# Norm sums in halves, mask and softmax scale as matmuls, second biases inside the expert scaling, first image's rows in the eighth bank

### Which function is being tuned?

```python
x = x + gelu(layer_norm(merge(selective_scan(group_norm(x)))))   # 4 directions, 16 states each
t = to_tokens(x)                                                 # 1024 tokens x 384
s = (q @ k.T) * 384 ** -0.5                                      # of layer_norm(t)
t = t + softmax(where(causal, s, -inf)) @ v
g = renormalised top 2 of softmax(layer_norm(t) @ gate_w + gate_b)        # 4 experts
t = t + sum_e g[e] * (gelu(layer_norm(t) @ w1[e] + b1[e]) @ w2[e] + b2[e])
# scan: h = h * exp(dt * A) + dt * u * B;  y = sum over states of h * C;  plus sum(Ds) * u
```

### Which lines change?

- The sums over channels of each norm are made by halves in different places of the slots, and the squares, the root and the scaling of the norm behind the scan move to other places.
- The causal mask is added to the scores by a matmul of the identity with `tri`, instead of by VectorE; the probabilities are divided by their sum where they are turned, by a matmul with a diagonal of the inverses, instead of by VectorE before a transpose.
- The second biases are no longer added by six matmuls and six additions per image, but within the scaling of each expert's output, which is three instructions instead of one; they lie in their own buffer, loaded once.
- `acc`'s first term, Ds times u, is written by ScalarE for images 1 to 3.
- In image 0, the next direction's rows go to bank 7 (`PO`) instead of bank 2, their copies one window earlier; both halves of the step sizes are taken in one window, from banks 7 and 2, and the two low-part copies one window later.

```diff
+            def scan_squares(b):
+                act.wait_ge(acc_turned, b * CT + CT)
                 for s in range(NH):
+                    act.activation(half(tmp, s), half(x1, s), ACT.Square).then_inc(ln_sq, 1)
...
+            def start_sum(b, j):
+                act.wait_ge(u_ready, b * CT + (j + 1))
+                act.wait_ge(acc_turned, (b - 1) * CT + (j + 1))
+                act.activation(acc[:, j, :], u[:, j, :], ACT.Copy, scale=dsum[:, j:j + 1]).then_inc(acc_init, 1)
...
             def copy_rows(b, k, s):
-                act.wait_ge(row_full, rows_use(b, k, s) + 1)
-                act.activation(xd[:, part], banks(RB), ACT.Copy)
-                act.activation(bcs[:, k % 2, part], banks(RB), ACT.Copy).then_inc(split_step, 1)
+                if from_first(b, k):
+                    act.wait_ge(first_full, first_use(b, k, s) + 1)
+                else:
+                    act.wait_ge(row_full, rows_use(b, k, s) + 1)
+                rows = banks(PO if from_first(b, k) else RB)
+                act.activation(xd[:, part], rows, ACT.Copy)
+                act.activation(bcs[:, k % 2, part], rows, ACT.Copy).then_inc(split_step, 1)
...
             def first_window(b, k, n):
+                if is_int(b, 0):
+                    if rows_at(b, k, n) is not None:
+                        copy_rows(*after, rows_at(b, k, n))
+                    if n - DT_N in range(CT):
+                        step_sizes(*after, n - DT_N, 0, PO)
+                        step_sizes(*after, n - DT_N, 1, RB)
+                    return
...
-                if n - DT_N in range(CT) and is_int(b, 0):
-                    step_sizes(*after, n - DT_N, 0, PO)
             def second_window(b, k, n):
-                if rows_at(b, k, n) is not None:
+                if rows_at(b, k, n) is not None and not is_int(b, 0):
                     copy_rows(*after, rows_at(b, k, n))
...
-                if n - DT_N in range(CT) and is_int(b, 0):
-                    step_sizes(*after, n - DT_N, 1, PO)
+                if is_int(b, 0):
+                    if n == DT_N:
+                        split_middle(*after)
+                    if n == DT_N + 1:
+                        split_last(*after)
...
             def maximum(b, i):
-                dve.tensor_tensor(sc[:, i * P:w], sc[:, i * P:w], tri[:], ALU.add).then_inc(sm_step, 1)
-                dve.wait_ge(sm_step, s0 + (3 * i + 1))
...
             def weights(b, i):
-                dve.tensor_scalar(prob[r][:, 0:w], prob[r][:, 0:w], rinv[:, r:r + 1], None, ALU.mult).then_inc(p_norm, 1)
+                dve.tensor_scalar(diag[:, r, :], ident[:], rinv[:, r:r + 1], None, ALU.mult).then_inc(p_norm, 1)
...
-            def second_biases(b):
-                for i in range(CT * NH):
-                    dve.wait_ge(b2_full, b * (CT * NH) + (i + 1))
-                    t = x1[:, i // NH, (i % NH) * HALF:(i % NH + 1) * HALF]
-                    dve.tensor_tensor(t, t, banks(PY + i % CT), ALU.add).then_inc(b2_add, 1)
...
             def expert_out(b, ec, chunk):
-                dve.tensor_tensor(y, y, tiles(gbc[:]), ALU.mult).then_inc(y_scale, 1)
+                for o in range(CT):
+                    ins = dve.scalar_tensor_tensor(out=y[:, o, :], in0=y[:, o, :], scalar=b2_sb[:, o, ec // NH:ec // NH + 1],
+                                                   in1=gbc[:], op0=ALU.add, op1=ALU.mult)
+                ins.then_inc(y_scale, 1)
...
             def side(b, m, part):            # VectorE
                 if part == 0:
-                    if m == T_NORM:
-                        scan_residual(b)
...
                 if part == 1:
-                    if m == 2:
-                        norm_scale(b * 3, x1)
-                    if m == T_GATE + 2:
-                        gate(b)
...
                 if part == 2:
-                            dve.wait_ge(ln_cent, b * (3 * NH) + NH)
-                            start_sum(b + 1)
+                    if m == 1:
+                        norm_scale(b * 3, x1)
+                    if m == 2:
+                        scan_residual(b)
...
-                    if m == T_GATE + 3:
-                        second_biases(b)
+                    if m == T_GATE + 2:
+                        gate(b)
...
             def make_rows(b, k, s):          # TensorE
+                first = from_first(b, k)
+                if first and s == 0:
+                    pe.wait_ge(dt_read, dt_use(b * K + k, 0, 0))
...
-                    mm = pe.matmul(banks(RB), xpw_sb[:, j, k, :],
+                    mm = pe.matmul(banks(PO if first else RB), xpw_sb[:, j, k, :],
...
             def scores(b, i):
+                pe.matmul(banks(PY, 2)[:, i * P:w], ident[:], tri[:], start=False, stop=True).then_inc(s_full, 1)
...
             def turn(b, i):
-                    mm = pe.transpose(banks(PH, 2)[:, s * P:(s + 1) * P], prob[i % 2][:, s * P:(s + 1) * P], ident[:])
+                    mm = pe.matmul(banks(PH, 2)[:, s * P:(s + 1) * P], prob[i % 2][:, s * P:(s + 1) * P], diag[:, i % 2, :],
+                                   start=True, stop=True)
...
             def side(b, m, part):            # TensorE
+                    if m == T_NORM:                       # part 0
+                        pe.wait_ge(x1_ssm, b * CT + (CT + 1))
+                        norm_mean(PY, x1, 0)
                     if m == T_GATE:
-                        pe.wait_ge(x1_attn, b * TT + TT)
-                        norm_mean(PY, x1)
+                        pe.wait_ge(x1_attn, b * TT + TT // NH)
+                        norm_mean(PY, x1, 0)
                     if m == T_GATE + 2:
-                        gate_scores(b)
+                        gate_scores(b, 0)
...
-                        norm_var(b * 3, tmp)              # part 1, slot 1
+                        norm_var(b * 3, tmp, 0)
+                        norm_mean(PY, x1, 1)              # part 1, slot T_NORM
+                        norm_mean(PY, x1, 1)              # part 1, slot T_GATE
-                        norm_var(b * 3 + 2, spare)        # part 1, slot T_GATE + 1
+                        norm_var(b * 3 + 2, spare, 0)
+                        gate_scores(b, 1)                 # part 1, slot T_GATE + 2
...
+                    if m == T_GATE + 1:                   # part 2
+                        norm_var(b * 3 + 2, spare, 1)
-                    if m == T_GATE + 3:
-                        second_biases(b)
```

More of the change, by code:

```diff
@@ L83, in build @@
         gb_sb = sb("gb_sb", [P, NE])
+        b2_sb = sb("b2_sb", [P, CT, NE])
+        diag = sb("diag", [P, 2, P])
         low_sb = sb("low_sb", [P, NE, NE])
@@ L273, in sums_use, with from_first, first_use @@
             return stat if is_int(b, 0) else x_use(b * K + (GN_K - K), SUM_N + stat)
+        def from_first(b, k):
+            return 0 < b * K + k <= K
+        def first_use(b, k, s):
+            return (b * K + k - 1) * NH + s
         def rows_at(b, k, n):
@@ L294, in count_first_uses @@
                     order.append(("b", k, n + 1, 0))
-                    if rows_at(0, k, n) is not None or sums_at(0, k, n) is not None:
+                    if sums_at(0, k, n) is not None:
                         order.append(("x", k, n))
@@ L359, in experts @@
             def experts(b):
+                sp.wait_ge(q_full, b * TT + TT)
                 for e in range(NE):
@@ L542, in _, with norm_squares @@
             act.wait_ge(b1_full, 16)
-            act.wait_ge(c_mem, 6)
+            act.wait_ge(c_mem, 5)
             act.activation(nega, ch[:, :, ALOG:ALOG + K * N], ACT.Exp).then_inc(c_exp, 1)
-            def norm_squares(c, src, sq, both=False):
+            def scan_squares(b):
+                act.wait_ge(acc_turned, b * CT + CT)
                 for s in range(NH):
-                    act.wait_ge(ln_cent, c * NH + (NH if both else s + 1))
-                    act.activation(half(sq, s), half(src, s), ACT.Square).then_inc(ln_sq, 1)
+                    act.activation(half(tmp, s), half(x1, s), ACT.Square).then_inc(ln_sq, 1)
+            def norm_squares(b, i, sq):
+                for s in range(NH):
+                    act.wait_ge(ln_cent, (b * 2 + i) * NH + (s + 1))
+                    act.activation(half(sq, s), half(xln, s), ACT.Square).then_inc(ln_sq, 1)
+            def start_sum(b, j):
+                act.wait_ge(u_ready, b * CT + (j + 1))
+                act.wait_ge(acc_turned, (b - 1) * CT + (j + 1))
+                act.activation(acc[:, j, :], u[:, j, :], ACT.Copy, scale=dsum[:, j:j + 1]).then_inc(acc_init, 1)
             def norm_rstd(c):
@@ L739, in side @@
                     if m == T_GATE + 1:
-                        norm_squares(b * 3 + 2, xln, spare)
+                        norm_squares(b, 1, spare)
+                    if m == T_GATE + 3:
+                        gate_exp(b)
                 if part == 1:
@@ L746, in side @@
                 if part == 2:
+                    if m == 0 and b + 1 < NB:
```

(69 more changed lines are left out.)

84 lines of the change are left out of this document (44 added, 40 removed).

### What does the profiler show before the change?

One profiled execution on the slowest core, in us unless ns is written; L12 is line 12 of the kernel. 1 busy time (PEld: TensorE's weight loads), 2 busy tenths in 40 slices (PEclk: granted clock), 3 DMA queues, 4 the chain that ended last, 5 costly groups with the idle time before them and its releaser, 6 DMA issues.

```text
span 4461.8 us, 26460 instructions
## 1 busy us (share of the span) xinstructions
PE 3525.3 (79%) x8961; PEld 1635.8 (37%) x9068; DVE 3294.7 (74%) x2096; ACT 2019.8 (45%) x2086; POOL 3082.3 (69%) x1423
## 2 busy tenths in 40 slices
PE   5656555557799998476898989376999997889999
PEld 2222222225334333244443433154343433644444
DVE  6898888889788888989788888898788886210000
ACT  2434244344465656453565656344566554211111
POOL 3787677789788988788789988798799885000000
PEclk8777777778799999778899999687999998989999
DMA  2111111101122233201232332111232231012222
GB/s 81 48 47 43 43 42 53 48 34 59 64 95 94 95 101 104 65 34 59 72 102 93 103 101 95 53 34 55 90 109 95 101 102 65 22 36 78 71 77 71
DMA packets 79295, 316.23 MB, mean 71 GB/s; under 512 B 9116, under 2 KB 16172, under 8 KB 79160
## 3 DMA queue, kind: packets, MB, share of 16 engines
q1 hardware_dynamic: 79160, 314.53, 20.9%
HBM read 306.57 MB, written 7.93 MB: 70 GB/s over the span
## 4 chain that ended last, share of the span: by engine, by line
PE 35%; DVE 28%; POOL 14%; ACT 12%; issue 10%; another core or an unknown queue 0%; DMA 0%; POOLq 0%; SPq 0%; DVEq 0%; ACTq 0%
DVE h L927 16%; PE ps L1428 12%; PE ps L1446 10%; POOL acc L513 7%; POOL h L497 7%; DVE dbu L912 5%; ACT ps L603 4%; PE ps L1176 3%; PE ps L1295 3%; ACT L603 2%; ACT hid L722 2%; DVE dtu L903 1%; ACT L722 1%; PE ps L1218 1%; PE ps L1355 1%
## 5 line engine op out<-in xcount | busy, mean ns | idle before, releaser
L497 POOL TENSOR_TENSOR h<-h,cbc 128x1024 f32<-128x1024 f32 (+1 forms) x768 | 1577.6, 2057 | 542.0 <-DVE h L927 538.3
L927 DVE TENSOR_TENSOR_SCAN h<-ps,dbu 128x1024 f32<-128x1024 f32 x768 | 1755.9, 2286 | 168.4 <-ACT ps L603 140.4
L513 POOL TENSOR_TENSOR acc<-acc,h 128x1024 f32<-128x1024 f32 x620 | 1471.6, 2386 | 123.7 <-DVE h L938 63.1
L603 ACT ACTIVATE ps<-dt,ch 128x1024 f32<-128x1024 f32 x768 | 858.9, 1118 | 1505.7 <-DVE h L927 1503.7
L1446 PE MATMUL ps<-hid,ring 128*128 128x512 f32 x2304 | 1077.3, 610 | 7.6 <-ACT gvar L565 5.4
L1428 PE MATMUL ps<-xln,ring 128*128 128x512 f32 x2304 | 1055.9, 604 | 34.3 <-ACT dt L593 23.7
L912 DVE TENSOR_TENSOR dbu<-dtu,ps 128x1536 f32<-128x1536 f32 (+2 forms) x576 | 898.8, 1560 | 206.6 <-PE ps L1261 174.6
L1428 PEld LDWEIGHTS ps<-xln,ring 128*128 128x128 f32 x2304 | 445.4, 194 | 566.6 <-issue 526.1
L1446 PEld LDWEIGHTS ps<-hid,ring 128*128 128x128 f32 x2304 | 445.7, 195 | 537.2 <-issue 506.0
L722 ACT ACTIVATE hid<-ps,b_sb 128x512 f32<-128x512 f32 x384 | 256.8, 686 | 455.4 <-PE ps L1428 453.7
L1261 PE MATMUL ps<-bcs,sel 128*128 128x512 bf16 (+2 forms) x496 | 191.9, 387 | 328.3 <-DVE dbu L912 225.9
(11 more groups left out here) (129 smaller groups left out, 2240.0 us busy)
## 6 DMA issues: line engine op xcount, KB each, us to landing
ring<-in_wpk SPq DMA_DIRECT2D x192, 768.0 KB, 4.2
cbc<-c_rows SPq DMA_DIRECT2D x256, 512.0 KB, 3.7
spare<-in_x SPq DMA_DIRECT2D x7, 1536.0 KB, 7.9
out<-x SPq DMA_DIRECT2D x4, 1536.0 KB, 6.2
ring<-qk_rows SPq DMA_DIRECT2D x4, 576.0 KB, 6.0
ring<-in_wqkv SPq DMA_DIRECT2D x4, 576.0 KB, 7.0
tmp<-in_gmat SPq DMA_DIRECT2D x4, 448.0 KB, 3.5
u<-in_x SPq DMA_DIRECT2D x1, 1536.0 KB, 7.9
```

The lines of the kernel that those rows point to most:

```text
L497: pool.tensor_tensor(h[:, j, first:], h[:, j, first:], cbc[:, n % 2, first:], ALU.mult).then_inc(hc_done, 1)
L513: pool.tensor_tensor(acc[:, j, :], so_far[:, j, :], h[:, j, :], ALU.add).then_inc(acc_done, count)
L603: act.activation(banks(DA, 2), dt[:, k % 2, j, :], ACT.Exp, scale=nega[:, j, n + k * N:n + k * N + 1]).then_inc(da_done, 1)
L927: dve.tensor_tensor_scan(rev(h[:, j, :], k), rev(banks(DA, 2), k), rev(dbu[:, n % 2, j, :], k), 0.0, ALU.mult, ALU.add).then_inc(scan_done, 1)
```

### What were the times without the change?

| | before |
|---|---|
| median of 3 runs | 4465.66 us (4465.62 to 4466.05) |
| the profiled execution's own time | 4463.97 us |
| its span | 4461.8 us |
| busy: PE / DVE / ACT / POOL | 79% / 74% / 45% / 69% |
| 30 to 860 us (image 0's scan): PE, DVE, ACT, POOL busy | 495.2, 712.2, 333.9, 614.9 us |
| 860 to 960 us (first norms of image 0 beside image 1) | 43.7, 85.9, 41.4, 69.9 us |
| 960 to 1100 us (attention tiles) | 107.1, 132.4, 65.4, 134.2 us |
| 1100 to 1215 us (third norm, gate, second biases) | 88.0, 87.8, 53.0, 83.5 us |
| 1215 to 1810 us (experts) | 547.3, 512.9, 363.2, 519.9 us |
| 3740 to 3920 us (tail: norms and attention) | 132.6, 50.0, 48.1, 9.9 us |
| 3920 to 4462 us (tail: gate, biases, experts) | 525.3, 35.8, 73.3, 0 us |

### What did the forecast say?

The prediction took chains across engines, not one engine, to bound the kernel where the change acts. Its terms, 18 + 18 + 63 + 11 - 5 = 105 us off 4466, gave about 4361, shaded to 4366 us, range 4320 to 4420.

### Did it help?

The edit saved 1.8% of the run time.

| | before | after |
|---|---|---|
| median | 4465.85 us | 4386.78 us (4385.26 to 4387.70) |
| ratio of the times, 95% interval | | 0.9822 (0.9805 to 0.9839) |
| the profiled execution's own time, its span | 4463.97, 4461.8 us | 4386.51, 4384.7 us |
| mean granted TensorE clock, as a share of full speed | 0.875 | 0.884 |

The kernel is 79 us (1.8%) faster. The granted clock is the one that the chip let TensorE run at; its two levels, 1.2 and 2.4 GHz, are 0.5 and 1.00. It is worked out from the traces: a slot goes from the start of its first scan to that of the next slot's, and the tail from the first scan of the last slot to the end of the span.

What follows compares the result with a forecast made beforehand.

Steps and rivals of the forecast that it cites:

- 18 us for the rows: Image 0, 8 row slots: rows in their own bank and copies one window earlier take off about 2.2 us each.
- 18 us for the step sizes: Image 0, 12 step-size slots: both halves under one table drop 2.56 us of loads each, 1.5 us on the path.
- about 21 us per image, 63 us in all: Images 1 to 3: gain from biases removed, three norms split, the gate moved and the first term taken off VectorE.
- about 7: Images 1 to 3: the second biases go altogether from TensorE, for about 7 us per image.
- splitting three norms saves about 3 us each: Images 1 to 3: twelve norm matmuls stand 7.9 us before the scan's B rows; splitting saves about 3 us per norm.
- The moved gate: Images 1 to 3: moving the gate saves about 2 us, within about 21 us per image.
- The scaling in three instructions: Expert scaling, 1.76 us before: three instructions cost an estimated 0.3 us more, 32 times; 5 us let through as loss.
- The tail, forecast 11 us: Tail: the biases' 10.6 us on the chain go, the gate's mean gives 2 us, extra mask matmuls take 2 us.
- The gate's mean by halves: Tail: taking the gate's mean by halves gives 2 us.
- In the attention tiles GpSimd sets the pace: Attention tiles, images 1 to 3: taking the mask and scaling from VectorE brings nothing, as GpSimd sets the pace.
- The strongest way to a slower result: Scalings far over 0.6 us each hold output banks, ScalarE's first terms delay GpSimd's sums: about 4485 us; slower at all 0.06.
- The shading of 5 us: Whole kernel: the summed forecast of about 4361 us raised to 4366 us, as stalls tend to be given back.

### Why was the prediction right, and which of its terms missed?

The forecast was 4366 us, in a range of 4320 to 4420; the kernel took 4386.8 us, 79 us less than before where 105 us were added up and 100 us forecast.

**Main cause.** Three parts carry the gain. The part in image 0 alone, put on the kernel before, took 42.5 us off; the removal of the bias matmuls and additions alone took 28.5 us off, the dearer scaling included; and with the norm sums whole again the changed kernel is 27.8 us slower. Together that is 98.8 us, more than the 79 us measured; with two other parts of the change undone (the mask and scaling by matmul, and the order of the centring) the kernel was 8.1 and 5.3 us faster. Part of what the norm sums in halves gave, and part of what the dearer scaling cost, is TensorE's granted clock and not work moved or saved.

**Image 0, forecast 18 us for the rows and 18 us for the step sizes: right, the rows undersized.** The step-size slots gave 17.9 us. The row slots gave 26.4 us, 3.3 us each where 2.2 us were counted. The 2.19 us idle before the split was not the whole price: VectorE formed the next input only after the split and the scan behind it. Now split and input both fit between two scans that start 3.9 us apart.

**Images 1 to 3, "about 21 us per image, 63 us in all": this step failed.** Slots 0 to 20, of which it spoke, gave 46 us (280.8 to 242.9 in slots 16 to 20, 478.0 to 469.5 in slots 5 to 15, nothing before them). The biases did what was said of them: slots 19 and 20 shrank by 6.9 us per image with the biases alone removed, against "about 7".

The term for the norms, "splitting three norms saves about 3 us each", gave the total that was forecast (27.8 us against 27) by luck. With the sums whole again, slots 0 to 4, where two of the three norms stand, were 0.9 us longer per image and not 6 us. Slots 16 to 20 were 4.3 us longer, for one norm. Its first twelve matmuls took 8.32 us whole, at a granted clock between 0.50 and 0.77, and 5.48 us in halves at 1.00; the twelve behind them 7.92 and 6.62 us. The forecast had priced such a group at 7.9 us and taken the gain for the B rows' place in the queue; it left the clock out. The remaining 2.9 us per image lay in slots 5 to 15, where there is no norm sum: slots 7 and 10 took 33.2 us together with the sums whole and 28.2 us with the halves. The kernel before took 28.2 us for them in image 1 and 33.3 us in images 2 and 3, and the same six matmuls in slot 10 took 2.84 us there at a clock of 1.00 and 5.08 us at 0.55.

The moved gate, "about 2 us", was not tried alone. With the norm sums whole, slots 16 to 20 took 85.3 us, and 86.7 us with only the biases removed from the kernel before, which leaves 1.4 us per image for it and all else that changed there.

The first five slots took 275.1 us before and 275.5 us after, in all three images together, although VectorE lost 4.2 us of first terms in each; with the norm sums whole they took 278.1 us. Two things go with that:

- The centring behind the scan was turned round to go tile by tile, so that it waits for the means of both halves. With it half by half again, the kernel took 4381.5 us, 5.3 us less, but of this 3.1 us lay in the tail; beside a scan the wait mostly turned into one for GpSimd, whose first sums follow the terms that ScalarE now writes. Off VectorE, the first terms were still on the path: one of them, 1.15 us, lies on the chain that ended last in image 1.
- The addition of the residual was moved one window earlier, from the start of slot 3 to the end of slot 2, into a place where GpSimd multiplies and adds without a pause. The same instruction, by shape, cost 1919 ns in the mean before and 2756 ns after. Groups of VectorE's instructions, busy us and mean ns, first before, then after:

```profile
L1002 DVE TENSOR_TENSOR x<-x,spare 128x1024 f32<-128x1024 f32 x12 | 22.4, 1919 | 1.4 <-ACT x L674 1.4
```

```profile
L1036 DVE TENSOR_TENSOR x<-x,spare 128x1024 f32<-128x1024 f32 x12 | 32.4, 2756 | 1.4 <-ACT x L705 1.4
```

That is 10.0 us more over three images. The two traces show the longer instructions; that putting them back would return the time was not tried, and is argued only.

**The scaling in three instructions, forecast 0.3 us each and 5 us in all: the size right, its effect undersized.** Three take 2.07 us where one took 1.76 us. With one instruction (and no second biases) the kernel took 4375.6 us, so they cost 11.2 us. Slot 31 of image 3 grew from 20.6 to 22.6 us although VectorE had only 0.31 us more to do. The other 1.69 us came from TensorE: it sat idle 1.19 us instead of 0.88 us for VectorE, and the twelve matmuls behind that took 7.11 us instead of 5.42 us, as the granted clock fell to 0.63 where it had stayed at 1.00. On the kernel before, the same three instructions went with only 5.5 us in the expert slots; their cost is not the same in every kernel.

**The tail, forecast 11 us: 3.6 us came.** The biases alone gave 12.6 us there, 2 us more than their matmuls. The mask and scaling by matmul cost 5.7 us where 2 us were counted: I had priced the mask matmul and taken a matmul with a diagonal to cost what a transpose costs, and it costs twice as much (1.80 us against 0.89 us for the last tile). The order of the centring cost another 3.1 us. The gate's mean by halves, forecast 2 us, gave 0.5 us (726.6 us, and 727.1 us with the sums whole).

**"In the attention tiles GpSimd sets the pace, so the mask and scaling taken from VectorE bring nothing there": nearly right.** Undone, slots 5 to 15 grew by 0.7 us per image, and the kernel as a whole was 8.1 us faster at 4378.7 us.

**The strongest way to a slower result, three dear scalings and first terms on ScalarE that start GpSimd's sums late, to 4485 us,** did not come. The three instructions do cost more than their own time, but that is 11 us, and not the 120 us that such a result would need. GpSimd's first sums do wait for ScalarE's first terms, but not longer than for VectorE's before: 9.85 us of idle time ahead of them in image 1, and 9.92 us before.

The shading of 5 us was for stalls handed back. The parts measured one by one leave about 6 us (98.8 - 8.1 - 5.3 = 85.4, against 79) that no run here assigns. The residual's 10 us could be in it, which is not shown. But 6 us is also less than the uncertainty of one such comparison: the interval of the measured ratio, 0.9805 to 0.9839, reaches 7.6 us to either side.

### What carries over to other kernels?

Where engines pass a tile round without slack, look for work that sits in the wrong window of the slot: a second bank and one window earlier took 3.3 us out of each row slot, and one pair of table loads for two activations 1.5 us out of each step-size slot. Work taken off a busy engine gains only if nobody waits for its result; follow its reader before counting it. And when an operation is moved for order's sake, check what the other engines do in its new place, and whether the engine it moves to carries it out at the same price. Before a gain or a loss is put down to the work that was moved, compare the granted clock of the same matmuls in both kernels: here two attention slots without a norm sum became 5.1 us shorter in an image when the norm sums elsewhere were halved, and 0.31 us of work made a slot 2.0 us longer.

### What did the runs show of the hardware?

**The same matmuls cost up to 1.8 times as much where the granted clock is low, and small shifts move such stretches.** In the kernel before, six score matmuls took 2.84 us at a clock of 1.00 in image 1 and 5.08 us at 0.55 in image 2; ahead of them TensorE had last sat idle for 1.38 and 2.89 us. In an expert slot the idle time grew from 0.88 to 1.19 us, and the twelve matmuls behind it from 5.42 to 7.11 us, at 0.63 in their first 3.1 us. In the third norm, twelve matmuls behind an idle time of 2.38 us took 8.32 us, and 5.48 us in two groups at 1.00.

**A float32 matmul with a diagonal costs twice a transpose.** Turning eight 128 x 128 blocks took 8 matmul records and 0.89 us by transposes and 16 records and 1.80 us by matmuls, in the same place of the tail of two kernels, both at a granted clock of 1.00, where the 48 attention matmuls that follow took 5.61 and 5.59 us. In all, 144 records became 288.

**VectorE and GpSimd slow each other where both read two tiles from SBUF.** The residual's addition, 128 x 1024 with both inputs in SBUF, took 1.17 us each in the tail, where GpSimd is idle (3.50 us for three), and 3.2 us each beside GpSimd. GpSimd's own two instructions grew as well. VectorE's line and GpSimd's in the same stretch of the kernel after:

```profile
1828.12 9.66 DVE L1036 TENSOR_TENSOR x<-x,spare 128x1024 f32<-128x1024 f32 x3
```

```profile
1825.46 4.67 POOL L519 TENSOR_TENSOR acc<-acc,h 128x1024 f32<-128x1024 f32 x2
1830.09 3.33 POOL L503 TENSOR_TENSOR h<-h,cbc 128x1024 f32<-128x1024 f32 x1
1833.50 3.20 POOL L519 TENSOR_TENSOR acc<-acc,h 128x1024 f32<-128x1024 f32 x1
```

GpSimd's instructions of this shape take 2.35 us alone; two took 3.33 and 3.20 us here. The Trainium skill, "SBUF — State Buffer", section "Who interferes with whom", says that a VectorE instruction with two SBUF inputs contends with a GpSimd instruction that reads SBUF, and that the one that comes second is blocked until the first is done. The trace agrees: 3.2 us is near VectorE's own 1.17 us plus a wait through most of one GpSimd instruction of 2.35 us, and GpSimd's extra 0.9 to 1.0 us is near one of VectorE's 1.17 us.

**Three small instructions on PSUM overlap.** Each scaling with a bias counts 749 ns in its group's mean, but three in a row took 2.07 us, not 2.25 us.
